# The causal-window mask of the first attention, written by ScalarE instead of added by TensorE

## The diff under test

After the exponentials of a unit and the copy to oah that follows them, ScalarE waits until the exponentials are finished (`a_ex`) and copies the mask, broadcast over the two maps, into the pair of score banks that they read. The score matmuls of the unit after next wait for this copy (`a_mk`) and accumulate onto it. The mask matmuls stay in the first two units only. Nothing is copied in the last two units.

```diff
+        a_mk = sem("a_mask_in_place")
@@ TensorE, a_unit
-                    wait(pe, a_ex, n - 1)
+                    wait(pe, a_mk, n - 1)
                     tok = slice(S * j, S * (j + 1))
                     for m in range(2):
                         sc = A_S[u % 2][:, m, 0:SW]
-                        pe.matmul(sc, idb[:, :], maskb[:, :], start=True, stop=False, skip_group_check=True)
+                        if first and u < 2:
+                            pe.matmul(sc, idb[:, :], maskb[:, :], start=True, stop=False, skip_group_check=True)
@@ ScalarE, a_unit
                     copy(by_head(oah[:, (u - 2) % 2, :, :]), by_block(bank(OB))).then_inc(a_o, 1)
+                if not drain and not (final and u >= UN - 2):
+                    act.wait_ge(a_ex, n + 1)
+                    copy(A_S[u % 2][:, :, 0:SW], maskb[:, :].unsqueeze(1).broadcast_to([128, 2, SW])).then_inc(a_mk, 1)
                 if first and u == 1:
```

## The program it belongs to

```python
q, k = rope(x @ Wq), rope(x @ Wk)           # 16 heads of 128, 4 key heads
q1, q2, k1, k2 = halves of 64 of q and k
s1, s2 = q1 @ k1.T / 8, q2 @ k2.T / 8
allowed = (j <= i) & (j >= i - 63)
s1, s2 = where(allowed, s, -1e30)
a1, a2 = softmax(s1), softmax(s2)
diff = relu(a1 - lam * a2)
diff = diff / (sum(diff) + 1e-6)
x = x + (diff @ v) @ Wo
```

## Baseline

| | before |
|---|---|
| time, median of 3 runs | 1450.19 us (1447.72 to 1450.21) |
| profiled execution: own time; span | 1452.13 us; 1450.3 us |
| mean granted TensorE clock | 0.975 |
| PE, DVE, ACT, POOL busy over the span | 94%, 58%, 47%, 33% |
| 100 to 200 us: PE, DVE, ACT busy | 97.66, 79.13, 67.70 us |
| 100 to 200 us: copies to oah, one per unit | 14 |
| mask matmuls in the whole kernel | 128, of 336 ns (median) |
| 500 to 540 us: PE busy; granted clock | 31.97 of 40 us; 0.77 |

### One profiled run, no edit

The page is one execution under the profiler, slowest core; times in us unless marked ns, Lnnn a source line. Parts: engine busy times, 40 slices in busy tenths (PEclk is TensorE's granted clock), DMA queues, the critical chain, the costliest instruction groups (busy, mean ns, idle before and its releaser), DMA issues.

```text
span 1450.3 us, 26637 instructions
## 1 busy us (share of the span) xinstructions
PE 1361.7 (94%) x9304; PEld 1068.6 (74%) x9304; DVE 841.7 (58%) x1977; ACT 676.0 (47%) x2707; POOL 473.9 (33%) x467
## 2 busy tenths in 40 slices
PE   5899999999999888999999999968999999999998
PEld 4677777877777665776776676657887878888787
DVE  7778778777777566655645646744433334333343
ACT  2676676767676553444443434453333232332322
POOL 2222112112211225534544534531124252433532
PEclk9999999999999889999999999976999999999999
DMA  5001001000102101001001001002115224254240
GB/s 204 23 23 38 16 16 52 17 16 16 31 16 85 33 1 60 11 1 70 1 1 70 1 1 55 1 1 86 31 37 127 59 84 94 36 127 72 37 101 29
DMA packets 29679, 64.49 MB, mean 44 GB/s; under 512 B 6784, under 2 KB 12032, under 8 KB 28288
## 3 DMA queue, kind: packets, MB, share of 16 engines
q1 hardware_dynamic: 29568, 63.05, 16.3%
HBM read 52.42 MB, written 2.23 MB: 38 GB/s over the span
## 4 chain that ended last, share of the span: by engine, by line
PE 70%; issue 13%; DVE 7%; POOL 7%; ACT 3%; DMA 0%; POOLq 0%; DVEq 0%; ACTq 0%; SPq 0%
PE ps L493 28%; PE ps L860 8%; PE ps L781 4%; PE ps L675 4%; PE ps L608 4%; PE ps L755 4%; PE ps L640 3%; PE ps L771 3%; POOL wcl L1668 2%; PE ps L651 2%; POOL ea L1619 2%; PE ps L763 2%; PE ps L631 2%; POOL sg L1753 2%; PE ps L548 1%
## 5 line engine op out<-in xcount | busy, mean ns | idle before, releaser
L1354 ACT ACTIVATE pt<-ps 128x512 f32<-128x512 f32 x128 | 76.7, 600 | 263.8 <-PE ps L624 134.0
L1753 POOL TENSOR_TENSOR sg<-sg,cw 128x512 f32<-128x512 f32 x88 | 113.6, 1290 | 235.9 <-ACT sg L1557 235.9
L1323 DVE TENSOR_TENSOR hh<-ps,sg 128x512 f32<-128x512 f32 x100 | 69.2, 692 | 203.4 <-POOL sg L1753 188.6
L1354 ACT ACTIVATE hhh<-hh 128x512 fp32r<-128x512 f32 x100 | 63.2, 632 | 232.5 <-DVE hh L1323 228.0
L1387 ACT ACTIVATE ea<-ps,negmax 128x64 f32<-128x64 f32 (+1 forms) x512 | 165.4, 347 | 6.0 <-DVE negmax L1067 6.0
L493 PE MATMUL ps<-xnh,wch 128*128 128x512 f32 x400 | 159.8, 400 | 0.5 <-DVE x_sb L1028 0.5
L1114 DVE TENSOR_TENSOR qcs<-ps,tabb 128x512 f32<-128x512 f32 x192 | 123.5, 686 | 62.8 <-PE ps L493 62.6
L493 PE MATMUL ps<-xnh,wcl 128*128 128x512 f32 x400 | 159.9, 400 | 0.0
L493 PE MATMUL ps<-xnl,wch 128*128 128x512 f32 x400 | 159.0, 397 | 0.0
L1619 POOL TENSOR_TENSOR ea<-ea,rden 128x128 f32<-128x128 f32 (+1 forms) x128 | 62.2, 507 | 246.0 <-DVE rden L1023 246.0
L860 PE MATMUL ps<-wch,hhh 128*128 128x256 f32 x400 | 114.8, 287 | 14.6 <-DVE x_sb L1311 8.1
(11 more groups left out here) (149 smaller groups left out, 3469.8 us busy)
## 6 DMA issues: line engine op xcount, KB each, us to landing
raw_w<-in_rawb_dram SPq DMA_DIRECT2D x4, 2432.0 KB, 9.2
kva<-ktmp SPq DMA_DIRECT2D x64, 128.0 KB, 2.3
cw<-comb_d SPq DMA_DIRECT2D x32, 256.0 KB, 5.0
raw_w<-in_rawc_dram SPq DMA_DIRECT2D x4, 1920.0 KB, 8.3
cw<-comb_d SPq DMA_DIRECT2D x16, 224.0 KB, 4.4
raw_a<-in_wqk_dram SPq DMA_DIRECT2D x4, 768.0 KB, 4.7
cw<-comb_d SPq DMA_DIRECT2D x16, 192.0 KB, 6.1
cw<-comb_d SPq DMA_DIRECT2D x16, 160.0 KB, 5.6
```

Source lines behind the costliest of these rows:

```text
L1323: dve.tensor_tensor(hh[:, par, :], bank(C_U[par]), sg[:, par, :], ALU.mult).then_inc(c_h, 1)
L1354: return act.activation(dst, src, ACT.Copy)
L1753: pool.tensor_tensor(sg[:, par, :], sg[:, par, :], cw[:, c % 2, t, :], ALU.mult).then_inc(c_hs, 1)
```

## On the chip

The edit saved 1.5% of the run time.

| | before | after |
|---|---|---|
| time, median of 4 runs | 1450.2 us (1447.72 to 1451.73) | 1428.72 us (1425.16 to 1429.69) |
| ratio to before | | 0.9849, 95% interval 0.9827 to 0.9872 |
| profiled execution: own time; span | 1452.13; 1450.3 us | 1425.16; 1423.4 us |
| PE, DVE, ACT, POOL busy over the span | 94%, 58%, 47%, 33% | 93%, 59%, 51%, 33% |
| 100 to 200 us: PE, DVE, ACT busy | 97.66, 79.13, 67.70 us | 95.64, 82.26, 82.49 us |

The kernel is 21.5 us faster; 25 were forecast. The traced pair lies further apart, 26.9 us, since the trace of before is of a run slower than all four timed ones and the trace of after is of the fastest. About 3 us of that pair go with the clock at the end of the first attention: before, TensorE was granted 0.84 from 510 to 540 us, while after it had 1.00 from 505 us on, and the last two units took 7.16 and 10.11 us against 5.61 and 8.56.

The account below looks back on a forecast made before the run. TensorE was taken to bound the first attention, on average also after the change. 30 us for removed mask matmuls less 6 of deductions gave about 25 us: 1425 us predicted, between 1417 and 1438.

Parts of the forecast that it names:

- A mask matmul was priced at 0.45 to 0.53 us a unit for the pair: TensorE, first attention: dropping a unit's two mask matmuls returns 0.45 to 0.53 us, 28 to 33 us in 62 units.
- The write was to take 0.8 us and fit into ScalarE's idle time: ScalarE, each unit: the 768-element mask write takes 0.8 us behind the copy to oah, where ScalarE idles 1.58 us.
- the 2 us that the prediction set aside for a late pt: ScalarE, units with a values or weight copy: the write may push pt by some tenths, 2 us off the gain.
- The prediction's way to no gain: ScalarE: the write into PSUM takes twice the estimate, pt and clips come 0.7 us later per unit, kernel ends at 1456.
- The loop through ScalarE and VectorE at 5.86 us: Exponentials, clips, oah to oal, differences, without the write: 5.9 us, close behind TensorE's short unit of about 5.8.
- 1 to 2 us off for the collisions: First attention: the loop is close behind TensorE's short units, long ones keep TensorE the limit; costs 1 to 2 us.
- 30 us for the matmuls: TensorE, first attention: the gain from removed mask matmuls entered in the sum, out of 28 to 33 us.
- The last units, 2 us off: First attention, last four units or so: fewer projections, bound by other engines, return little; 2 us off.

## Afterwards

### Why the prediction was near, and where its sum was off

**The main cause, shown.** The kernel got 21.5 us faster (1450.2 to 1428.7; 25 were forecast) because TensorE, which was the limit in the first attention, no longer executes 124 mask matmuls, and the write that replaces them stands where ScalarE was idle. With ScalarE's write added but the mask matmuls kept the kernel took 1453.1 us against 1450.8 without it (ratio 1.0009, interval 0.9999 to 1.0018): the write gives nothing and costs almost nothing. With neither the matmuls nor the write it took 1423.7.

**A mask matmul was priced at 0.45 to 0.53 us a unit for the pair: too low.** From the last output-projection matmul to the transposes TensorE needed 2.29 us before and needs 1.70 after: 0.59 us a unit, 36.6 us in 62 units. The prediction took the distance from the start of a mask matmul to that of the first score matmul, and expected to lose some of it; but the scores of the two maps now run through as one row of 32, and that row is shorter too (1.49 us against 0.82 for each half before). The Trainium skill, in "TensorE: Matmul & The Clock Gate", section "Back-to-back issue gap", gives N / 2.4 + 2.5 ns for an isolated gap at the full clock; for 384 columns that is, as an estimate by that page, 0.16 us, or 20 us for 124. The trace shows more: 0.27 us from the start of a mask matmul to the next start, and 0.295 for each by the shortening of a unit.

**The write was to take 0.8 us and fit into ScalarE's idle time: right.** It takes 0.85. In the short unit from which the prediction had read ScalarE's idle time it waited 1.58 us for the transposes before; with the write nothing of that is left, and pt, the copy of the transposed weights, comes right behind the write. In the unit of four with a copy of the values it waited 2.03 us before and still waits 1.05. TensorE's waits for pt were 0.5 us in all from 100 to 400 us, so the 2 us that the prediction set aside for a late pt were hardly needed. That the place matters and not the amount was shown by moving the write ahead of oah, the copy of the product with the values: the same instructions, 1456.0 us, slower than before the change. There the write is in the loop exponentials, oah, oal (the rest that VectorE forms from oah), differences, clips, and a short unit takes 6.77 us. The prediction's way to no gain, a write of twice 0.8 us, did not come about. Its price was loose: pt later by 0.7 us in 62 units is 43 us against a gain of 28 to 33, which would end at 1460 us or more and not at 1456.

**The loop through ScalarE and VectorE at 5.86 us: right.** The prediction added it up from exponentials, oah, oal, differences and clips, without the write. The short units now take 5.89 to 5.91 us, so they are at the loop, and the long ones give TensorE the time back.

**"1 to 2 us off for the collisions": the step that failed, in size.** The prediction took this off for units that the loop would hold, and missed a second chain. In units 8 to 11 of a group ScalarE copies tiles of the next group's weights behind the exponentials (the prediction counted one unit per group with a weight copy); GpSimd waits for each to subtract it, and only then normalises the weights that TensorE's transposes wait for; then pt, clips and the next exponentials: about 7 us a round, whatever TensorE does (unit 10 took 6.98 us before and 6.95 after). Units 8 to 13 went from 44.67 to 43.31 us in the second group, 1.4 us of the 3.5 that the removed matmuls were worth, so some 6 us in three groups were not returned. With GpSimd's subtraction moved behind the normalisation they took 40.46 us and the kernel 1417.8, 10.9 us less. The same move in the kernel before the change gave 5.7 us, so about half of that 10.9 is the move's own and the other half is what the chain kept from the change: without the chain the change is worth about 27 us, with it 21.5. The units place only part of this: without the chain, too, the six return 2.51 us of the 3.5, so the chain kept 1.15 us a group there. That the forecast still came within 3.5 us is in part luck: it took 30 us for the matmuls, 6.6 less than the 36.6 that TensorE saves, and this nearly cancels the 6 us that it missed here.

The trace had shown it beforehand: TensorE's waits for this normalisation were 4.7 us in six pieces between 100 and 400 us, and became 10.1 in six. They were 4.7 with the write and the mask matmuls and 10.0 with neither, so it was the shorter unit of TensorE that lengthened them and not the write. GpSimd had been idle for 5.86 us before one such subtraction; the denominators for the normalisation were there at 229.98 us, and it began behind the subtraction, at 232.31. The Trainium skill, in "PSUM — Partial Sum Buffer", section "Engine vs sequencer instructions", calls the queues of ScalarE, VectorE and GpSimd strict FIFO; the trace agrees, with 2.3 us for which the normalisation was ready and stood behind a subtraction that was not.

**The last units, 2 us off: open.** The prediction expected little from the last four, which have fewer projections. The traces can't tell. The last two of the first attention took 3.1 us less after the change, but at a higher granted clock (1.00 against 0.84), and the changed kernel with GpSimd's subtraction moved had 7.16 and 10.13 us again, at 0.83.

**What stays open.** The kernel with neither matmuls nor write was 5.0 us faster than the changed one, with intervals that barely overlap. The traces place 3 us of it at the very start, 0.9 of them with the write in the second unit and 1.40 before any write had been made, in part at a lower granted clock; whether this comes back in every launch was not tried. The prediction had no term for the start, where the changed kernel's trace is 2.1 us behind that of before (54.46 against 52.36 us at the first copy to oah). The traced pair as a whole is 26.9 us apart and the medians 21.5, and where these 5 us lie the traces of one launch each do not show.

### What to carry to other kernels

Work taken from the limiting engine can go almost for nothing to an engine that is 68% busy, if it is placed in the gap in which that engine waits for the limiting one; placed ahead of a result that another engine waits for, the same instruction cost all of the gain and more. Before counting on a gain in every unit, look at the units one by one: those that do more than the others may already be held by another chain, and the short waits of the limiting engine (six of up to 1 us here) name it. An instruction that waits for late data, such as a preparation for the next stage, belongs behind the work that others are waiting for: here that alone was worth 10.9 us after the change and 5.7 before it.

### What was not expected of the hardware

The score matmuls ran faster than their share: 32 in a row took 1.49 us to the transposes, 46.6 ns each, against 0.82 us for 16 before, 51 ns each (255.74 to 256.56). And in the traces of all four kernels with the write, TensorE's granted clock was 0.66 in 30 to 35 us from the start, against 1.00 in the three without it. As the first write comes at 35.8 us in the changed kernel, it is not the write itself. Nor do the other three keep the full clock: the kernel before had 0.50 from 47.5 to 50 us, the same kernel with GpSimd's subtraction moved 0.66 from 35 to 40, and the one with neither matmuls nor write 0.65 from 45 to 47.5. So in each trace the clock falls once or more in the first 50 us; what sets the place the runs do not show.
